# Three graph convolutions that take in their layer norm, with degrees worked out earlier and grouped attention denominators

## The diff under test

The weights of the three convolutions are centred once, (I - mean) W, at the start of the first stage, and kept with the centring matrix in `gcn_w`. A convolution is then one block: each tile of `xT` is multiplied by centred weights and by the centring matrix in one product of 256 columns; ScalarE squares and sums the second half, takes the root, and VectorE scales the first half by column into `Z`. The first 4 groups of these products stand ahead of the adjacency products, the others between them. The last four tiles are taken chunk by chunk, so that the four chunks end one after another. The identity of the third convolution is added with 16 products by `ident`. Degrees and their spread copies are worked out in the MoE combine. Four adjacency tiles are loaded ahead, in the stage before, for the attention and for each convolution. In the attention the denominators' bf16 products are done for four steps at a time, with eight mask buffers, and `used` is raised after the numerators.

```diff
+deg = sb("deg", [P, 2, NT])
+gcn_w = sb("gcn_w", [P, 4, P])
+gcn_b = [None, sb("gcn_b2", [P, 1]), sb("gcn_b3", [P, 1])]
...
+                for k in range(3):
+                    sp.dma_start(raw_w[:, k, :], io[f"l{k + 1}_W"]).then_inc(raw_in, 16)
+                for k in (1, 2):
+                    sp.dma_start(gcn_b[k][:, :], io[f"l{k + 1}_b"]).then_inc(raw_in, 16)
...
+                pe.wait_ge(raw_in, 16 * 5)
+                pe.wait_ge(centre_set, 1)
+                for k in range(3):
+                    ins = pe.matmul(bank[4][:, k * P:(k + 1) * P], gcn_w[:, 3, :], raw_w[:, k, :], start=True, stop=True)
+                ins.then_inc(cw_done, 1)
...
+                dve.tensor_tensor(gcn_w[:, 3, :], ident[:, :], mean_w[:, :], ALU.subtract).then_inc(centre_set, 1)
...
+                act.wait_ge(cw_done, 1)
+                act.copy(gcn_w[:, 0:3, :], bank[4][:, 0:3 * P].rearrange("p (k d) -> p k d", k=3))
...
-                issue_a(sp, base + NT)
+                issue_a(sp, base + NT + RING)
...
+        GROUP = 4
         a_part = [sb(f"a_{k}", [P, NB, CW], scope=s5) for k in ("pos", "neg")]
-        a_mask = [sb(f"m_{k}", [P, NB, CW], BF16, s5) for k in ("pos", "neg")]
+        a_mask = [sb(f"m_{k}", [P, 2 * GROUP, CW], BF16, s5) for k in ("pos", "neg")]
...
-                    s = it % NB
+                    if it % GROUP == 0 and it >= 2 * GROUP:
+                        dve.wait_ge(den_mm, it // GROUP - 1)
+                    s, m = it % NB, it % (2 * GROUP)
                     dve.tensor_scalar(a_part[0][:, s, :], a, 0.0, None, ALU.max)
                     dve.tensor_scalar(a_part[1][:, s, :], a, 0.0, None, ALU.min)
-                    dve.tensor_scalar(a_mask[0][:, s, :], a, 0.0, None, ALU.is_gt)
-                    ins = dve.tensor_scalar(a_mask[1][:, s, :], a, 0.0, None, ALU.is_lt)
+                    dve.tensor_scalar(a_mask[0][:, m, :], a, 0.0, None, ALU.is_gt)
+                    ins = dve.tensor_scalar(a_mask[1][:, m, :], a, 0.0, None, ALU.is_lt)
...
-                act.wait_ge(used, NT * (q + 1))
+                act.wait_ge(den_mm, NT // GROUP * (q + 1))
...
                             for k in range(HEADS):
-                                pe.matmul(bank[b + k][:, :], G[h][:, s, k * P:(k + 1) * P], a_part[h][:, s, :], start=first, stop=last)
-                            ins = pe.matmul(bank[b + 3][0:9, :], g9[h][:, j, :], a_mask[h][:, s, :], start=first, stop=last)
+                                ins = pe.matmul(bank[b + k][:, :], G[h][:, s, k * P:(k + 1) * P], a_part[h][:, s, :], start=first, stop=last)
                         ins.then_inc(used, 1)
                         it += 1
+                        if j % GROUP == GROUP - 1:
+                            for i in range(j - GROUP + 1, j + 1):
+                                for h in signs:
+                                    ins = pe.matmul(bank[b + 3][0:9, :], g9[h][:, i, :], a_mask[h][:, (q * NT + i) % (2 * GROUP), :],
+                                                    start=(i == 0 and h == 0), stop=(i == NT - 1 and h == signs[-1]))
+                            ins.then_inc(den_mm, 1)
...
+        @block.sync
+        def _(sp):
+            issue_a(sp, 2 * NT + RING)
+
+        @block.scalar
+        def _(act):
+            act.wait_ge(deg_sum, 2)
+            act.activation(deg[:, :, :], deg[:, :, :], ACT.Sqrt).then_inc(deg_root, 1)
+            act.wait_ge(deg_set, 1)
+            for v in range(2):
+                for i in range(NT):
+                    ins = act.activation(d_blk[:, v, i, :], ident[:, :], ACT.Copy, scale=deg[:, v, i:i + 1])
+                    if i % 4 == 3:
+                        ins.then_inc(deg_diag, 1)
+            for g in range(2 * NC):
+                act.wait_ge(deg_spread, g + 1)
+                act.copy(chunk(spread_d[g // NC], g % NC), bank[5 + g % 3][:, :]).then_inc(deg_copied, 1)
...
+            dve.wait_ge(deg_mm, 1)
+            dve.tensor_tensor(deg[:, 0, :], bank[4][:, 0:NT], diag_col[:, :], ALU.add).then_inc(deg_sum, 1)
+            dve.wait_ge(deg_sum, 1)
+            dve.tensor_scalar(deg[:, 1, :], deg[:, 0, :], 1.0, None, ALU.add).then_inc(deg_sum, 1)
+            dve.wait_ge(deg_root, 1)
+            dve.reciprocal(deg[:, :, :], deg[:, :, :]).then_inc(deg_set, 1)
...
+            for i in range(NT):
+                ins = pe.matmul(bank[4][:, i:i + 1], tile(rowsum, i), ones[:, 0:1], start=True, stop=True)
+            ins.then_inc(deg_mm, 1)
+            for g in range(2 * NC):
+                pe.wait_ge(deg_diag, g + 1)
+                if g >= 3:
+                    pe.wait_ge(deg_copied, g - 2)
+                c = g % NC
+                pe.matmul(bank[5 + g % 3][:, :], ones[:, :], d_blk[:, g // NC, 4 * c:4 * c + 4, :].rearrange("p t d -> p (t d)"),
+                          start=True, stop=True).then_inc(deg_spread, 1)
...
+def gcn(tag, base, k, normed=None, eye=False):
+
+    with ExitStack() as s1, nc.Block() as block:
+        Z = sb(f"Z_{tag}", [P, NT, P], scope=s1)
+        ssq, std, rstd = (sb(f"{t}_{tag}", [P, NT], scope=s1) for t in ("ssq", "std", "rstd"))
+        bias = gcn_b[k]
+        xz_mm, ssq_set, rooted, step, z_cp, out_mm, out_t, rect = (
+            sem(f"{tag}_{s}", s1) for s in ("xz_mm", "ssq_set", "rooted", "step", "z_cp", "out_mm", "out_t", "rect"))
+
+        def staged(i):
+            return bank[4 + i // 2 % 4][:, (i % 2) * 2 * P:(i % 2 + 1) * 2 * P]
+
+        @block.sync
+        def _(sp):
+            issue_a(sp, base + NT)
+
+        @block.tensor
+        def _(pe):
+            def pair(p):
+                if p >= 4:
+                    pe.wait_ge(z_cp, p // 2 - 1)
+                for i in (2 * p, 2 * p + 1):
+                    ins = pe.matmul(staged(i).rearrange("p (a d) -> p a d", a=2), tile(xT, i), gcn_w[:, k:4:3 - k, :], start=True, stop=True)
+                ins.then_inc(xz_mm, 1)
+
+            def spread(j, c):
+                n = base + j
+                return pe.matmul(bank[c][:, :], Z[:, j, :], ring[:, n % RING, c * CW:(c + 1) * CW],
+                                 start=(j == 0), stop=(j == NT - 1))
+
+            def itself(j):
+                pe.matmul(bank[j // 4][:, (j % 4) * P:(j % 4 + 1) * P], Z[:, j, :], ident[:, :], start=False, stop=False)
+            for p in range(4):
+                pair(p)
+            for j in range(NT - RING):
+                wait_a(pe, base + j)
+                if j % 4 == 0:
+                    pe.wait_ge(z_cp, j // 4 + 1)
+                for c in range(NC):
+                    ins = spread(j, c)
+                ins.then_inc(a_used, 1)
+                if eye:
+                    itself(j)
+                if j < 2:
+                    pair(4 + 2 * j)
+                    pair(5 + 2 * j)
+            pe.wait_ge(z_cp, 4)
+            for c in range(NC):
+                if c == NC - 1 and eye:
+                    for j in range(NT - RING, NT):
+                        itself(j)
+                for j in range(NT - RING, NT):
+                    if c == 0:
+                        wait_a(pe, base + j)
+                    ins = spread(j, c)
+                    if c == NC - 1:
+                        ins.then_inc(a_used, 1)
+                if c < NC - 1:
+                    ins.then_inc(out_mm, 1)
+
+        def finished(eng, c):
+            if c < NC - 1:
+                eng.wait_ge(out_mm, c + 1)
+            else:
+                eng.wait_ge(a_used, base + NT)
+
+        @block.scalar
+        def _(act):
+            for q in range(4):
+                for i in range(4 * q, 4 * q + 4):
+                    act.wait_ge(xz_mm, i // 2 + 1)
+                    ins = act.activation(tile(hT, i), staged(i)[:, P:2 * P], ACT.Square, accum_out=ssq[:, i:i + 1])
+                ins.then_inc(ssq_set, 1)
+                act.wait_ge(ssq_set, q + 1)
+                act.activation(std[:, 4 * q:4 * q + 4], ssq[:, 4 * q:4 * q + 4], ACT.Sqrt, bias=eps[:, 0:1], scale=1.0 / P).then_inc(rooted, 1)
+            if bias is not None:
+                for c in range(NC):
+                    if normed is None:
+                        finished(act, c)
+                        src = bank[c][:, :]
+                    else:
+                        act.wait_ge(out_t, c + 1)
+                        src = chunk(hT, c)
+                    act.activation(chunk(hT, c), src, ACT.Relu, bias=bias[:, 0:1]).then_inc(rect, 1)
+
+        @block.vector
+        def _(dve):
+            link = Chain(dve, step)
+            for q in range(4):
+                four = slice(4 * q, 4 * q + 4)
+                dve.wait_ge(rooted, q + 1)
+                link(dve.reciprocal(rstd[:, four], std[:, four]))
+                if normed is not None:
+                    link(dve.tensor_tensor(rstd[:, four], rstd[:, four], deg[:, normed, four], ALU.mult))
+                for i in range(4 * q, 4 * q + 4):
```

(100 more changed lines are left out.)

## The computation

```python
def _layernorm(x):                      # no gain, no bias
    return (x - mean(x)) / sqrt(var(x) + 1e-5)

x = x + L0_gnn(ln(x), adj, ...)         # signed graph attention and two GRU cells
x = x + L0_ffn(ln(x), ...)              # mixture of experts (MoE)
x = x + L1_gnn(ln(x), adj, W)           # relu((d[:,None] * adj * d[None,:]) @ H @ W), d = adj.sum(1)**-0.5
x = x + L1_ffn(ln(x), ...)              # tree of small layers
x = x + L2_gnn(ln(x), adj, W, b)        # relu(adj @ (H @ W) + b)
x = x + L2_ffn(ln(x), ...)
x = x + L3_gnn(ln(x), adj, W, b)        # with adj + I, d = (adj + I).sum(1)**-0.5, bias, relu
x = x + L3_ffn(ln(x), ...)              # product-key memory and attention

# in L0_gnn, per head:
att = softmax(where(adj > 0, e_plus, where(adj < 0, e_minus, -9e15)))
out = (att * adj) @ hW                  # numerator: exp-weighted, times adj; denominator: exp-weighted mask
```

## Baseline

| stage | from the trace, us from the start of the span |
|---|---|
| graph attention, all adjacency loads | sync engine's loads from 56.45 to 346.02 |
| MoE combine | first memset at 587.15, last add on `xT` over at 619.5 |
| first convolution | first load 620.39, first load of the next stage 712.31 |
| second convolution | first load 1112.88, first load of the next stage 1193.92 |
| third convolution | first load 1318.85, first load of the next stage 1417.75 |
| last stage (product keys and attention) | 1417.75 to the end |
| loads of adjacency tiles | 80 of 1024.0 KB, median 5.0 us from issue to landing |
| engines busy over the span | PE 3145.0, DVE 2012.5, ACT 1423.1, POOL 2083.9 |

### One profiled run, no edit

The page is one execution under the profiler, slowest core; times in us unless marked ns, Lnnn a source line. Parts: engine busy times, 40 slices in busy tenths (PEclk is TensorE's granted clock), DMA queues, the critical chain, the costliest instruction groups (busy, mean ns, idle before and its releaser), DMA issues. The chain is left out here.

```text
span 4073.1 us, 54565 instructions
## 1 busy us (share of the span) xinstructions
PE 3145.0 (77%) x16668; PEld 2339.2 (57%) x16669; DVE 2012.5 (49%) x7601; ACT 1423.1 (35%) x4240; POOL 2083.9 (51%) x2268
## 2 busy tenths in 40 slices
PE   8799468677689867787787787787788778778777
PEld 3333244336446446676676666666667667667666
DVE  7655422647423265545555555445544554555543
ACT  0265110020014134444444444444344344444443
POOL 0000110023300057777777777777777777777774
PEclk8899788659899878888998998889888898899899
DMA  4221024005440523333333333333333333333332
GB/s 147 83 82 42 24 77 166 3 24 159 122 169 5 176 73 105 105 106 104 105 106 106 106 106 106 105 106 107 105 106 106 105 106 107 105 105 106 105 105 74
DMA packets 179942, 403.43 MB, mean 99 GB/s; under 512 B 43708, under 2 KB 92868, under 8 KB 170949
## 3 DMA queue, kind: packets, MB, share of 16 engines
q0 software_dynamic: 103424, 279.19, 23.7%
q1 hardware_dynamic: 62404, 114.47, 8.3%
q10 hardware_dynamic: 13824, 6.30, 0.6%
HBM read 392.84 MB, written 6.95 MB: 98 GB/s over the span
## 5 line engine op out<-in xcount | busy, mean ns | idle before, releaser
L1757 POOL DMA_INDIRECT table_rows<-in_tables,row_i x2048 | 1948.8, 952 | 639.6 <-issue 616.5
L1788 PE MATMUL psum<-pick_diag,table_rows 128*128 128x128 f32 x4096 | 841.5, 289 | 80.6 <-DMA table_rows<-in_tables,row_i 80.2
L1790 PE MATMUL psum<-table_rows,pick_diag 128*128 128x128 f32 x4096 | 831.2, 286 | 0.0
L1788 PEld LDWEIGHTS psum<-pick_diag,table_rows 128*128 128x128 f32 x4096 | 666.1, 204 | 91.5 <-DMA table_rows<-in_tables,row_i 91.2
L1790 PEld LDWEIGHTS psum<-table_rows,pick_diag 128*128 128x128 f32 x4096 | 662.2, 203 | 0.0
L1870 ACT ACTIVATE pick_diag<-ident,w 128x128 f32<-128x128 f32 x2064 | 630.3, 390 | 0.0
L1811 PE MATMUL psum<-ring,kv 128*128 128x128 f32 x2238 | 412.2, 361 | 220.5 <-ACT ring L1879 220.5
L1811 PEld LDWEIGHTS psum<-ring,kv 128*128 128x128 f32 x2238 | 382.2, 267 | 254.3 <-ACT ring L1879 254.3
L2009 DVE TENSOR_TENSOR r<-r 128x1 f32<-128x1 f32 x123 | 20.0, 162 | 845.4 <-PE psum L1814 845.4
L1776 PE MATMUL psum<-kv,ring 128*128 128x512 f32 (+3 forms) x648 | 286.1, 575 | 94.1 <-ACT kv L1864 82.2
L1806 PE MATMUL psum<-ident,ring 128*128 128x128 f32 x1119 | 167.7, 287 | 155.7 <-ACT ring L1879 154.0
(11 more groups left out here) (536 smaller groups left out, 4654.4 us busy)
## 6 DMA issues: line engine op xcount, KB each, us to landing
ring<-in_adjT SPq DMA_DIRECT2D x80, 1024.0 KB, 5.0
table_rows<-in_tables,row_i POOLq DMA_INDIRECT x2048, 2.8
node_w<-in_fff_w SPq DMA_DIRECT2D x192, 64.0 KB, 2.1
node_w<-in_fff_w ACTq DMA_DIRECT2D x96, 64.0 KB, 2.0
node_w<-in_fff_w POOLq DMA_DIRECT2D x96, 64.0 KB, 2.3
ew<-in_moe_w SPq DMA_DIRECT2D x8, 514.0 KB, 3.9
l_ew<-in_l_ew SPq DMA_DIRECT2D x1, 1536.0 KB
h_scat<-zero SPq DMA_DIRECT2D x1, 1280.0 KB, 5.3
```

Of the source, the lines that this page charges most:

```text
L1757: pool.indirect_dma_start(rows[:, t % SLOTS, k, :], None, io["tables"], bass.IndirectOffsetOnAxis(ap=row_i[:, t % (2 * SLOTS), k:k + 1], a ...
L1788: pe.matmul(bank[4][:, 2 * KEYS:2 * KEYS + P], rows[:, slot, k, 0:P], diag[:, c % 2, k, :], start=(k == 0), stop=(k == TOP - 1))
L1790: ins = pe.matmul(bank[4][:, 2 * KEYS + P:2 * KEYS + 2 * P], diag[:, c % 2, k, :], rows[:, slot, k, P:2 * P], start=False, stop=(k == TOP ...
```

## Timing with the edit

Faster: a run takes 1.6% less time than it did.

The changed kernel takes 4010.43 us, the median of four runs (4005.88 to 4013.54), beside 4073.99 us for the kernel before in the same measurement: a ratio of 0.9844, 95% interval 0.9827 to 0.9861, so 63.6 us faster. Measured once more later, without any edit and again beside the kernel before, it took 4000.54 us (3996.93 to 4003.14) against 4072.71, a ratio of 0.9823 (0.9807 to 0.984). The profiled executions have spans of 4073.1 us before and 4008.4 us after, 64.7 us apart.

What follows compares the result with a forecast made beforehand. Where the change touches, TensorE or the chain of small steps ahead of it was taken to set the time. Convolutions 56, grouping 14, first wait 6, less 7 gave about 69 us: 4003 us, range 3986 to 4024.

Steps and rivals of the forecast that it cites:

- Heads: Three convolutions, before the first adjacency product: 31, 22 and 34 us replaced by 7 to 8, giving about 20, 11 and 22.
- Tails: Convolutions, from the last product to the next stage: 6, 4 and 10 us shrink to about 3, some 11 us in all.
- The wait for the last tiles: Each convolution's last four adjacency tiles, wanted within one chunk's time: about 2.5 us of waiting each, 7 to 8 in all.
- The attention's grouping: Attention: grouping by four keeps one float32/bf16 seam of four, saving 48 times 0.3, 14 us.
- The tiles loaded ahead for the attention: Start of the attention: tiles loaded ahead spare its first wait, some 6 us.
- The price of the loads ahead: Combine may lose about 5 us beside 4 MB of loads; tree's last store stands behind another 4 MB; 7 in the sum.
- The way to a slower end: All three convolutions: adjacency products largely at the lower clock, up to 55 us each, about 4090 us; slower had chance 0.02.
- six passes of 0.43 us: Attention: six float32 passes at 0.43 us, about 2.56 us of a step's 3.08.

## Afterwards

### Why the prediction was right

The main cause of the measured 63.6 us is that the chain of small steps ahead of the adjacency products (the head) in the three convolutions is nearly gone: it was 30.7, 21.8 and 33.5 us long and is 6.5, 7.4 and 7.7. The convolutions fell from 271.8 to 219.2 us. With the layer norm put back alone they took 246.5 us and the kernel 4035.56, so folding the norm in is 27.3 of these 52.5 us. The other 25.3 are what moving the degrees away and the shorter tails give together; no run puts the degrees alone back. With the last four tiles taken tile by tile again the convolutions took 220.0 us, so the shorter tails, less the wait that comes with them, are only about 1 us of it. That the loads ahead made the heads short is ruled out: without them the convolutions took 218.9 us.

Forecast were 4003 us and a gain of 69; measured were 4010.4 and, measured again, 4000.5, both in the range of 3986 to 4024. Step by step:

- Heads: 53 us net were forecast, heads of 7 to 8 us and 3.5 us of weight products moved in between the adjacency products. The heads lost 64.4 us and the products in between take 3.8 us per convolution (twice 1.89), so about 53 net. This step held.
- Tails, from the last adjacency product to the next stage: 11 us. Of about 6, 4 and 10 us, 2.0, 2.0 and 2.8 are left, some 13 us less; but about 3.4 of these went to the 16 products that add the identity in the third convolution. This step held, within a microsecond or two.
- The wait for the last tiles: 2.5 us each was forecast, 2.24, 2.45 and 2.16 were measured. Not foreseen was that after the wait a chunk of the first two convolutions took 4.7 instead of 3.4 us, so the term is 9.5 rather than 7 to 8.
- The attention's grouping: 14 us. With the grouping undone alone the attention and the second GRU took 263.5 us instead of 252.6, so 10.9 us; beside three further kernels with the grouping, in which they took 250.2, it is 13.3. The mechanism held, and the size was somewhat less.
- The tiles loaded ahead for the attention: 6 us was forecast, and this was mis-sized. From the start of the stage to the first product it is 4.7 us in place of 7.6, so 2.9 us; with the grouping undone the attention and the second GRU were 3.1 us shorter than before.
- The price of the loads ahead: about 5 us for the combine, and 7 in the sum with the tree's store, which leaves 2 for the store. The combine lost 2.3 us and the way from the store to the next stage 7.1, together 9.4: the store was under-priced. It landed in 12.6 us behind 4 MB of loads and in 5.1 without them; put ahead of them, it left 29.7 us to the next stage instead of 37.3. The Trainium skill, page "DMA: Bandwidth & Descriptors", section "Queues, rings and completion order", states that the sync engine's transfers go through one row of rings and that each ring's descriptors are consumed in order; the traces agree, as the store was late behind the loads and not ahead of them.
- Missing from the sum was what the short tails give the stages behind them. Eight passes of the norms behind the three convolutions took 6.13, 5.37 and 6.69 us before and 3.67 each after, and with the last tiles taken tile by tile again 5.7 to 6.2. Behind the third convolution this gain is not sure: as measured again, the changed kernel took 5.37 us there.

That the sum came out within 5 us of the first trace is in part luck. There the convolutions gave 52.5 us (56 forecast), the attention 14.0 (20) and the stages with loads ahead lost 9.4 (7), so these terms fell 12 us short in all; 7.5 us in the other stretches, which the sum did not hold, made up for most of it. Only part of that are the norms behind the shorter tails: 2.65 us lie ahead of the attention, a stretch in which four of the seven traces with this same code gained at most 1.3.

The way to a slower end, adjacency products at the lower clock, did not come about: the granted clock was 0.97 to 1.00 behind the heads. The 4090 us that were given for it do not follow from its price of up to 55 us in each convolution, which on top of 4003 would be up to about 4170. A smaller slip is six passes of 0.43 us put at 2.56, which are 2.58.

Of the 63.6 us no more than a few can be put to a single small step by the total alone, since the same kernel was 10 us apart in two measurements. With the grouping undone the total was the same to 0.1 us although the attention was 10.9 us longer; the stage decides, and the 6.9 us by which the tree's scores happened to be shorter came with a granted clock of 0.81 instead of 0.66 in unchanged code. The Trainium skill, page "TensorE: Matmul & The Clock Gate", section "What's actually happening", states that one and the same kernel has different numbers of slow products before the clock rises, from run to run; these traces agree, with 7 us in one stage. What moved the last stage from the first load of the query weights on, 2622.8 us in the first trace of the changed kernel, 2617.2 in the second and 2619.8 before, stays open.

### What to carry to other kernels

Where a dense stream of products already runs at full clock, look at what must be done before its first product: a normalization that is a scale per row or column can be taken in by the products and one scaling, and here that was worth 27.3 us of the 52.5 that the convolutions gave. Before loading ahead, compare the head with the time of a load, 6.2 us against 5.0 here: the loads ahead bought nothing, and queued before a store on the critical path they cost 7.1 us. Price a small change by the stretch that it touches, and the total only with a control measured beside it.

### What the hardware showed beyond that

How long TensorE idled at the end of a stage went with the clock in which the next one began. In the traces of the eight runs, the eight passes of the norms behind the convolutions took 3.67 us in all twelve cases after 2.1 to 2.3 us of idling (granted clock 1.00 in the first of them), and 5.4 to 6.7 us in all six after 3.9 us and more (0.58 and 0.67 in two of them). In between the length of the pause alone does not tell: after 2.9 to 3.0 us, behind the third convolution, they took 3.67 us twice and 5.37 four times, in the changed kernel itself once each. And a wait of 2.24 us within a dense stream was followed by one slow chunk of 4.7 us in the first trace, one of 2.17 us at the same place in the second trace by none.

Three small products appended to the end of the first stage, for centring the weights, shortened TensorE's idling behind it from 4.12 to 3.44 us. The next stage's first eight passes, 6.14 us before, then took 3.70 us in three of the seven traces with these products and 5.40 in the other four, after the same pause.

Where float32 and bf16 products meet, about 0.3 us go per pair of changes: one group of four steps takes 11.46 us, four single ones 12.3, three pairs fewer.
